# Two loads swapped, and the order of work planned anew, in an eight-core graph-network kernel

**Profile.** How to read it: one execution, slowest core, us unless ns; L and a number is a source line. 1 busy time by engine, 2 the same in 40 slices (tenths; PEclk the granted TensorE clock), 3 DMA queues, 4 the chain that set the end, 5 groups by cost and what they waited for, 6 DMA issues and landing times.

```text
span 153.2 us, 2785 instructions; the slowest of 8 cores (151.5 to 153.2 us)
## 1 busy us (share of the span) xinstructions
PE 144.1 (94%) x872; PEld 117.1 (76%) x872; DVE 129.0 (84%) x441; ACT 117.5 (77%) x317; POOL 30.1 (20%) x54
## 2 busy tenths in 40 slices
PE   5979999999999999999999999999999999978991
PEld 2347665755869968989899989878999997867781
DVE  3559999999989697868699997488897998999893
ACT  3228979979985739985897768564969989999980
POOL 2246356033232953000000000000000031323000
PEclk9999999999999999999999999999999999999999
DMA  3778810000000000000000000000000000000125
GB/s 97 192 165 240 271 57 0 0 2 0 2 0 4 0 0 2 0 4 0 0 0 0 4 4 0 0 0 4 0 0 0 4 0 0 0 0 6 36 83 157
DMA packets 7183, 5.12 MB, mean 33 GB/s; under 512 B 768, under 2 KB 6144, under 8 KB 7168
## 3 DMA queue, kind: packets, MB, share of 16 engines
q1 hardware_dynamic: 7168, 4.94, 11.6%
HBM read 3.89 MB, written 1.05 MB: 32 GB/s over the span
## 4 chain that ended last, share of the span: by engine, by line
PE 66%; ACT 16%; DVE 14%; issue 2%; DVEq 0%; ACTq 0%
PE bank L1134 16%; PE bank L1128 9%; PE bank L1120 9%; PE bank L1122 8%; ACT h L868 6%; PE bank L1010 5%; PE bank L1087 3%; PE bank L1078 3%; PE bank L1095 2%; PE bank L1109 2%; ACT z L926 2%; PE bank L1114 2%; DVE u L731 2%; DVE st L569 2%; DVE u L724 2%
## 5 line engine op out<-in xcount | busy, mean ns | idle before, releaser
L926 ACT ACTIVATE z<-bank,gb 128x128 f32<-128x128 f32 (+3 forms) x102 | 42.6, 462 | 11.9 <-PE bank L1134 6.8
L1134 PE MATMUL bank<-e,WhhT 128*128 128x128 f32 (+2 forms) x160 | 29.9, 331 | 0.2 <-DVE e L796 0.2
L499 POOL TENSOR_TENSOR rs<-ve,half 128x4 f32<-128x4 f32 (+1 forms) x17 | 16.8, 991 | 49.0 <-DVE ve L580 49.0
L1134 PEld LDWEIGHTS bank<-e,WhhT 128*128 128x128 f32 x160 | 23.2, 191 | 3.5 <-DVE e L796 0.5
L1120 PE MATMUL bank<-hH,WihH 128*128 128x256 f32 (+2 forms) x72 | 22.2, 326 | 0.0
L868 ACT ACTIVATE h<-x,nb,rs 128x128 f32<-128x128 f32 x48 | 20.0, 487 | 1.8 <-POOL nb L503 1.7
L1122 PE MATMUL bank<-hH,WihL 128*128 128x256 f32 (+2 forms) x72 | 20.5, 300 | 0.0
L1128 PE MATMUL bank<-hL,WihH 128*128 128x256 f32 (+2 forms) x72 | 17.2, 302 | 0.0
L1120 PEld LDWEIGHTS bank<-hH,WihH 128*128 128x128 f32 x72 | 13.6, 189 | 0.7 <-ACT z L926 0.2
L1122 PEld LDWEIGHTS bank<-hH,WihL 128*128 128x128 f32 x72 | 13.6, 189 | 0.6
L1128 PEld LDWEIGHTS bank<-hL,WihH 128*128 128x128 f32 x72 | 11.6, 188 | 0.7 <-DVE hL L813 0.2
(11 more groups left out here) (147 smaller groups left out, 344.6 us busy)
## 6 DMA issues: line engine op xcount, KB each, us to landing
xin<-in_x SPq DMA_DIRECT2D x8, 128.0 KB, 5.4
WihT<-in_wih_t SPq DMA_DIRECT2D x1, 1024.0 KB, 12.4
out<-xin SPq DMA_DIRECT2D x8, 128.0 KB, 1.8
WhhT<-in_whh_t SPq DMA_DIRECT2D x1, 768.0 KB, 11.7
rows_bc<-in_rows SPq DMA_DIRECT2D x1, 320.0 KB, 7.2
mats<-in_sem_gcn_w SPq DMA_DIRECT2D x1, 320.0 KB, 9.9
graph_t<-in_graph SPq DMA_DIRECT2D x1, 256.0 KB, 4.6
attW<-in_att_w SPq DMA_DIRECT2D x1, 64.0 KB, 9.7
```

Of the source, the lines that this page charges most:

```text
L499: return g.tensor_tensor(rs[c][:, of], ve[c][:, 0, of], half[:, of], ALU.pow)
L926: return a(dst, src, ACT.Tanh, bias=gb[:, p - 1, which:which + 1], scale=(1.0 if which == G else 0.5) * (1.0 if p == 1 else 0.5))
L1134: ins = mm_(dst, weights[:, which * P:(which + 1) * P], x_, start=False, stop=True, skip_group_check=True)
```

**Timings so far.**

- time, median of 3 runs: 154.44 us (154.35 to 154.46)
- profiled execution, its own time: 154.94 us
- span of the profiled core (core 2): 153.2 us
- spans of all cores: 151.5 to 153.2 us
- TensorE busy: 144.1 us (94%)
- VectorE busy: 129.0 us (84%)
- ScalarE busy: 117.5 us (77%)
- GpSimd busy: 30.1 us (20%)
- VectorE busy from 15 to 30 us: 14.66 us
- one group of four recurrent products (L1134) in the chain that ended last: 0.86 us
- chain that ended last, by engine: PE 66%, ACT 16%, DVE 14%, issue 2%

**Computes.**

```python
h = relu(layernorm(x));  x = x + L0(h)   # gated graph layer: two adjacency products, three gates
h = relu(layernorm(x));  x = x + L1(h)   # sum over k of adj_k @ (h @ W[k]), k = 0..2, plus bias
h = relu(layernorm(x));  x = x + L2(h)   # two graph convolutions (Wg0, bg0, Wg1, bg1), then LSTMs
#   for p in 1..4: windows of p nodes through LSTM p, last state written back
h = relu(layernorm(x));  x = x + L3(h)   # graph attention (W, a) with a masked softmax
```

**Patch.** The load of `mats` is issued before that of `rows_bc`. All starts in `PLAN` are new, so that on each engine some steps stand in another order; no step is added or taken away. The core of the diff, with a few of the changed starts (those of steps that read the two loads, and of steps near them):

```diff
             load(3)
+            sp.dma_start(mats[:, :, :], sem_gcn_w.rearrange("k f o -> f k o")).then_inc(loaded["mats"], 16)
             sp.dma_start(rows_bc[:, :, :], rows[:, :, :].to_broadcast([P, 5, P])).then_inc(loaded["rows_bc"], 16)
-            sp.dma_start(mats[:, :, :], sem_gcn_w.rearrange("k f o -> f k o")).then_inc(loaded["mats"], 16)
             sp.dma_start(WihT[:, :, :], wih_t.rearrange("k d g -> d k g")).then_inc(loaded["wih"], 16)
...
     "act": {
-            "fh0": (808,), "sWH": (19861,), "Wg0H": (20275,), "W2H": (34689,), "W1H": (37930,),
+            "fh0": (800,), "sWH": (16092,), "Wg0H": (16506,), "W2H": (44497,), "W1H": (45013,),
...
-            "h0": (8461, 10855, 14399, 15947), "hT": (10365, 13909, 19371, 22514),
-            "tanh": (12403, 17495, 22356, 28622), "u1": (12913, 18005, 23634, 29831),
+            "h0": (8745, 10915, 14544, 18962), "hT": (10398, 13969, 18472, 22058),
+            "tanh": (12463, 16693, 22548, 28385), "u1": (12973, 17415, 23397, 29594),
...
     "dve": {
...
-            "a_in": (9816,), "out0": (10014,), "out1": (10266,), "a_out": (13479,), "dr": (13973,), "biasH": (16486,),
-            "biasL": (17301,), "W3H": (24372,), "bgH": (24705,), "bgL": (31100,), "nbrs": (38719,), "y1c": (41600,),
+            "a_in": (9849,), "out0": (10047,), "out1": (10930,), "a_out": (11254,), "dr": (18440,), "biasH": (19812,),
+            "biasL": (21696,), "W3H": (24135,), "bgH": (24468,), "bgL": (30863,), "nbrs": (38482,), "y1c": (40113,),
...
-            "st1": (17819, 22270, 27865, 38919), "ag1": (18692, 23143, 29270, 39792),
+            "st1": (17271, 21970, 27628, 38682), "ag1": (18144, 22872, 29033, 39555),
...
     "pool": {
...
-            "sem0": (10565,), "sem1": (10807,), "sWL": (20720,), "Wg0L": (21685,), "W3L": (48156,), "W1L": (49389,),
-            "W2L": (50753,), "W4L": (51986,),
+            "sem0": (16562,), "sem1": (17252,), "sWL": (17494,), "Wg0L": (35077,), "W3L": (47108,), "W1L": (48341,),
+            "W2L": (49574,), "W4L": (54533,),
```

More of the change, by code:

```diff
@@ L107 @@
         "const": {
-            "warm1": (1556,), "warm0": (5872,), "colsum": (8528,), "brs": (34000,), "brsW": (39302,),
+            "warm1": (1556,), "warm0": (5872,), "colsum": (8528,), "brs": (31908,), "brsW": (39375,),
         },
         "front": {
-            "outb": (8754, 12007, 16867, 17333), "inb": (9220, 12473, 18265, 17799),
-            "hT": (9725, 12939, 18731, 21874), "in": (10247, 13379, 19171, 22945),
-            "gates": (11111, 15107, 20114, 26574), "out": (14243, 16003, 21010, 32116),
[3 rows of a table removed]
+            "outb": (8754, 12040, 16036, 19136), "inb": (9220, 12506, 17366, 20498),
+            "hT": (9758, 12972, 17832, 20964), "in": (10280, 13412, 18272, 21404),
+            "gates": (11144, 15140, 19602, 26337), "out": (14276, 16502, 22708, 31044),
[3 rows of a table added]
         },
         "gcn": {
-            "q": (37348, 42706, 50465, 60031), "w0": (42007, 44954, 53330, 63395), "w1": (44050, 46703, 56825, 65156),
-            "w2": (47607, 49036, 59127, 67467),
+            "q": (38471, 42261, 49319, 59789), "w0": (41562, 44712, 53088, 63153), "w1": (43808, 47890, 56583, 64914),
+            "w2": (46461, 50223, 58885, 67225),
         },
         "lstm": {
[5 rows of a table removed]
[5 rows of a table added]
         },
         "pair": {
-            "3.0xig": (82828, 90115), "3.0xfo": (85518, 91975), "3.1xig": (85983, 95642), "3.1xfo": (86913, 96572),
-            "3.1rig": (87843, 97502), "3.1rfo": (88979, 98638), "3.2xig": (91045, 99852), "3.2xfo": (92440, 101490),
-            "3.2rig": (93370, 103080), "3.2rfo": (94506, 104216),
+            "3.0xig": (81878, 89873), "3.0xfo": (84396, 92663), "3.1xig": (85741, 95400), "3.1xfo": (86671, 96330),
+            "3.1rig": (87601, 97260), "3.1rfo": (88737, 98396), "3.2xig": (90803, 99610), "3.2xfo": (91733, 101908),
+            "3.2rig": (93128, 102838), "3.2rfo": (94264, 103974),
         },
         "last": {
[5 rows of a table removed]
[5 rows of a table added]
         },
         "att": {
[5 rows of a table removed]
[5 rows of a table added]
         },
@@ L150 @@
         "const": {
-            "fh0": (808,), "sWH": (19861,), "Wg0H": (20275,), "W2H": (34689,), "W1H": (37930,),
+            "fh0": (800,), "sWH": (16092,), "Wg0H": (16506,), "W2H": (44497,), "W1H": (45013,),
         },
         "front": {
[6 rows of a table removed]
[6 rows of a table added]
         },
         "gcn": {
-            "qH": (38451, 43809, 51568, 61840), "hin": (52057, 50174, 60259, 68570),
+            "qH": (39574, 43364, 50422, 61752), "hin": (48744, 51326, 60171, 68328),
         },
         "lstm": {
[7 rows of a table removed]
[7 rows of a table added]
         },
         "pair": {
[4 rows of a table removed]
[4 rows of a table added]
         },
         "last": {
[10 rows of a table removed]
[10 rows of a table added]
         },
         "att": {
[5 rows of a table removed]
[5 rows of a table added]
         },
@@ L200 @@
         "const": {
-            "half": (876,), "warm": (877,), "identr": (1614,), "fst": (3325,), "fag": (3822,), "fve": (4078,),
-            "ebH": (6362,), "in0": (6568,), "ebL": (6699,), "colsum": (8953,), "rsL": (9291,), "in1": (9492,),
-            "a_in": (9816,), "out0": (10014,), "out1": (10266,), "a_out": (13479,), "dr": (13973,), "biasH": (16486,),
-            "biasL": (17301,), "W3H": (24372,), "bgH": (24705,), "bgL": (31100,), "nbrs": (38719,), "y1c": (41600,),
-            "gb": (42876,), "gbO": (47289,), "gbIF": (48477,), "W4H": (49327,), "w1": (66930,), "w2": (84387,),
@@ L206 @@
-            "maskr": (84585,), "w2r": (102844,), "w1r": (119439,),
+            "half": (875,), "warm": (876,), "identr": (1613,), "fst": (3334,), "fag": (4930,), "fve": (5186,),
+            "ebH": (6380,), "in0": (6746,), "ebL": (6877,), "colsum": (8953,), "rsL": (9324,), "in1": (9525,),
+            "a_in": (9849,), "out0": (10047,), "out1": (10930,), "a_out": (11254,), "dr": (18440,), "biasH": (19812,),
+            "biasL": (21696,), "W3H": (24135,), "bgH": (24468,), "bgL": (30863,), "nbrs": (38482,), "y1c": (40113,),
@@ L207 @@
+            "gb": (46844,), "gbO": (49664,), "gbIF": (53957,), "W4H": (54035,), "w1": (57410,), "w2": (80923,),
+            "maskr": (81121,), "w2r": (94685,), "w1r": (94875,),
         },
         "front": {
[8 rows of a table removed]
[8 rows of a table added]
         },
         "gcn": {
-            "qL": (40350, 44439, 52499, 63044), "y0": (42975, 45929, 55594, 64363),
-            "y1": (46686, 47874, 57996, 66327), "hinL": (53096, 50804, 61015, 69200),
+            "qL": (40313, 43994, 52612, 62497), "y0": (42530, 46241, 54368, 64158),
+            "y1": (45638, 49061, 57754, 66085), "hinL": (50751, 52008, 60927, 69191),
@@ L221 @@
         },
         "lstm": {
[6 rows of a table removed]
[6 rows of a table added]
         },
         "pair": {
-            "3.0c": (84951, 93023), "3.0h": (87120, 95643), "3.1ig": (90485, 100405), "3.1fc": (90905, 100825),
-            "3.1c": (91446, 101366), "3.1h": (92603, 102424), "3.2ig": (96075, 105409), "3.2fc": (96496, 106124),
-            "3.2c": (97037, 106665), "3.2h": (98095, 107815),
+            "3.0c": (85275, 91996), "3.0h": (86333, 94265), "3.1ig": (90151, 100081), "3.1fc": (90645, 100501),
+            "3.1c": (91186, 101042), "3.1h": (92416, 102100), "3.2ig": (95457, 105167), "3.2fc": (96172, 105882),
@@ L234 @@
+            "3.2c": (96713, 106423), "3.2h": (97771, 107481),
         },
         "last": {
[8 rows of a table removed]
[8 rows of a table added]
         },
         "att": {
[6 rows of a table removed]
[6 rows of a table added]
         },
@@ L255 @@
         "const": {
-            "ones": (803,), "zero": (942,), "ident": (1289,), "frs": (4403,), "fnb": (5205,), "dg": (10162,),
-            "sem0": (10565,), "sem1": (10807,), "sWL": (20720,), "Wg0L": (21685,), "W3L": (48156,), "W1L": (49389,),
-            "W2L": (50753,), "W4L": (51986,),
+            "ones": (802,), "zero": (941,), "ident": (1288,), "frs": (5511,), "fnb": (7733,), "dg": (7883,),
+            "sem0": (16562,), "sem1": (17252,), "sWL": (17494,), "Wg0L": (35077,), "W3L": (47108,), "W1L": (48341,),
+            "W2L": (49574,), "W4L": (54533,),
         },
         "front": {
[3 rows of a table removed]
[3 rows of a table added]
         },
         "att": {
-            "wh1": (132019, 116642, 123411, 128080), "rs3": (135918, 122166, 127120, 130780),
-            "nb3": (137007, 123255, 128209, 131869),
+            "wh1": (132006, 116382, 122997, 128093), "rs3": (135895, 122037, 127133, 130767),
+            "nb3": (136984, 123126, 128222, 131856),
         },
```

**Predicted.** TensorE, busy 144.1 of 153.2 us, left about 9 us of gaps, with VectorE about 98% busy early. Loads 0, early order half of 0.5 us, later stages zero: 154.44 - 0.25 = 154.2 us, between 153.5 and 154.9 us.

**After the run.** The edit cost 0.55% of the run time.

The changed kernel takes 155.26 us (median of 20 runs) against 154.48 us for the kernel before in the same runs: ratio 1.0055, 95% interval 1.0045 to 1.0065. By the ratio it is 0.85 us slower (0.55% of 154.48 us). The prediction was 154.2 us, between 153.5 and 154.9 us. The medians contain a few disturbed runs that the ratio leaves out.

What follows compares the result with a forecast made beforehand.

Steps and rivals of the forecast that it cites:

- The loads: Bias rows and matrices at the start: swapped, each lands by about 16.3 us at the latest; worth 0.
- The step that failed: VectorE and ScalarE, 15 to 30 us: chain 1's gates go about 0.5 us sooner, half kept, 0.25 us gained.
- the term itself: VectorE, ahead of chain 0's second statistics: two bias copies, 0.22 + 0.29 us, move later in the same busy stretch.
- The later stages: Mostly bound by TensorE's own work: reordering worth zero on average, with a scatter of some 0.5 us.
- the strongest way to the other side: Last stages: one chain late by one recurrent group (0.86 us), half showing, 154.9 us; slower by over 0.2%: chance 0.25.
- The upper bound of 154.9 us: End of the kernel: half of one late group of recurrent products (0.86 us) shows there, giving 154.9 us.
- VectorE's share (98% busy): From 15 to 30 us VectorE is about 98% busy and on the chain that ended last.

Runs made afterwards that it cites:

- a third one: The kernel before with only VectorE's early order of the changed kernel, loads and the orders of GpSimd and ScalarE as before: ratio 1.0146 (1.0101 to 1.0192).

**Why the prediction missed.**

**The loads.** It was said that both loads land by about 16.3 us at the latest and that their exchange is worth nothing. The worth came out. The landing time was read from one core and did not hold on all: in the changed kernel the matrices landed at 11.1 to 14.3 us and the bias rows at 14.3 to 17.6 us. Nothing waited for them, as the new order reads the bias rows at 19.9 us or later. With the loads exchanged alone the kernel measured 0.9994 of before (0.9967 to 1.0021), but on one of its 8 cores the bias rows landed at 18.42 us, their first reader, which the old order has earlier, waited 1.33 us for them, and that core took 1.4 us longer than the others. The other way round, the new order reads the matrices at 15.6 to 16.4 us, and in the kernel before they landed at 16.3 to 18.8 us. By these times the new order needs the exchange; a kernel with the new order and the old loads was not run.

**Where the time went.** The main cause is one exchange of neighbours on VectorE at 36 us. The new order puts x1 of chain 3 (the sum that ends its layer L0) directly behind x1d of chain 1 (a sum with the adjacency's diagonal); both read two operands from SBUF. GpSimd's tiny nb2 of chain 0 (the shift of its third normalisation, 128x4 elements, 0.20 us beside a step that reads PSUM) starts during the first and ends only when the second does: 1.11 us instead of 0.52 us, and chain 0's relus and all that follow wait; in the changed kernel the chain that ended last runs through them. With h1L of chain 2 (the low part of its relus), which reads PSUM, put back between the two, the course from chain 1's gates to the end of the last output step, 134.35 us before the change, fell from 135.21 to 134.69 us, 0.52 us of the 0.86 us lost, and the kernel measured 1.0004 of before (0.9977 to 1.0031).

The second cause is the start of e of chain 0 (the first gated sum, at 14 us). The new order took the work away that VectorE did while it waited for ScalarE, dr (a row sum, TENSOR_REDUCE) among it, and left BATCH_NORM_AGGREGATE as the last step ahead of the wait. After that step e started 0.50 us after the semaphore event of its wait, with dr in between 0.09 us after it. With dr alone moved back the course was 0.45 us shorter (134.76 us) and the kernel measured 1.0029 of before (1.0008 to 1.0051). Why is not settled: the moved dr also shortened VectorE's idle time ahead of e from 1.35 to 0.77 us. GpSimd's small step beside e (128x4 elements) is an unlikely cause: it kept its distance to the event in both kernels, and in a third one it ran beside e and did not hold it. The two sizes add up to 0.97 us. They were not undone together in one kernel without other edits; the rest of the new order would then be about 0.1 us better than the old one.

That rest was measured in a kernel with VectorE's order ahead of e, h1L, and GpSimd's sWL (the low part of the stacked weights) all back at their old places and everything else new: 134.21 us against 134.35 us, 0.14 us better, and ratio 0.9972 (0.9951 to 0.9993). sWL had to go back with them: with e early and sWL at its new place, sWL meets x1 of chain 0, which then lasts 1.48 us instead of 0.68 us.

**The step that failed.** The prediction said that the two bias copies (0.51 us) leave the stretch ahead of chain 0's second statistics, that chain 1's gates go half a microsecond sooner, and that half of it stays. It counted only which steps stand where on one engine, and took every step's duration and start delay as fixed. The copies did leave, but the statistics started at 17.94 us instead of 17.89 us: the gain was used up by e, 0.46 us late. Chain 1's tanh went 0.3 us sooner (17.23 instead of 17.54 us) and then waited for VectorE, so that its u1 was 0.04 us later. With e early and the meetings gone, the statistics did start 0.51 us sooner, so the term itself was real; the whole new order then reached the end 0.14 us sooner, where 0.25 us had been counted.

**The later stages.** They were given zero on average, and the strongest way to the other side was placed there, in recurrent products interleaved anew, with 154.9 us. The sign of that sentence was what happened and its place was wrong. The loss was made in the first 40 us: with only steps of that stretch put back and every later stage in the new order, the kernel was no slower than before (ratio 0.9972). That it came out slower, as this sentence allowed, was luck and not its mechanism. The upper bound of 154.9 us came from half of one group of products (0.86 us) and was too low by 0.36 us, since two losses of half a microsecond in series on the busiest stretch had no place in it.

**Why it could have been seen.** The row of nb2 in the kernel before already said 0.52 us where its equals said 0.19 to 0.25 us, with its end 0.06 us behind x1d. In `PLAN` x1 of chain 3 moves from 35901 to 35067 and h1L of chain 2 from 35304 to 35671, so x1 now stands ahead of h1L, right at that spot. The prediction read VectorE's share (98% busy) and not what stood beside it on GpSimd.

The Trainium skill, page "SBUF — State Buffer", section "Who interferes with whom", states that a VectorE instruction with two SBUF inputs contends with a GpSimd instruction that reads SBUF. The same page of the Trainium skill, section "SBUF: two separate sides", states that the one which starts first gets the shared port pair for its whole length. The traces agree in both directions: in the kernel before nb2 lasted until x1d ended, and where sWL came first, 0.04 to 0.06 us ahead, x1 of chain 0 lasted 1.48 us instead of 0.68 us. They go beyond that rule in one point: in the changed kernel nb2 did not get in between two such steps in a row. They differ in another: nb0 of chain 2 (the same small step), which started within 0.02 us of e of chain 0 (which also reads two SBUF operands), ran its usual 0.20 us beside it in two kernels, 8 of 8 cores; there the measurement decides.

**What to carry to other kernels.**

Before a reordering is priced by durations, mark on VectorE and GpSimd the steps with two SBUF inputs and see which of them come to stand side by side; a small GpSimd step on a chain's path needs a VectorE step with a PSUM operand or one input beside it. Take a step that lasts longer than its equals (0.52 us against 0.20 us) as the sign of a meeting that a neighbour's move can double. And compare the course from a common event on each core, not the spans: here the spans fell by 0.2 us while the kernel lost 0.85 us.

**What the runs showed of the hardware.**

- A GpSimd step on 128x4 elements lasted 0.20 us beside a VectorE step that reads PSUM, 0.52 us when it started during one with two SBUF inputs (128x512) and 1.11 us when a second such step followed; its end lay 0.06 us behind theirs (8 of 8 cores in each kernel). Started within 0.02 us of a row of 128x128 steps with two SBUF inputs, it lasted 0.20 us; why is open.
- The order of arrival decides who is lengthened: sWL (0.99 us on GpSimd), 0.04 to 0.06 us ahead, stretched VectorE's x1 from 0.68 to 1.48 us, and x1 ended 0.55 us after it.
- On VectorE one SCALAR_TENSOR_TENSOR (e of chain 0) started 0.49 to 0.50 us after the semaphore event of its wait when BATCH_NORM_AGGREGATE was the last step ahead of the wait, and 0.08 to 0.10 us after it when a TENSOR_REDUCE was (8 of 8 cores in two kernels each). The cause is open.
- Which order is harmless depends on everything ahead: making e early by 0.5 us moved x1 of chain 0 beside sWL and cost more than it brought (135.47 us instead of 135.21 us from chain 1's gates to the end).
